# A four-layer graph network on one core: constants loaded by two queues, edge additions one step earlier, six gathers placed between the last powers

## The chip, the cores and the metric

The kernel runs on one core of a Trainium2 chip. The metric is the device time of one execution in microseconds (us), the median of several executions. The core has TensorE (PE, matrix products), VectorE (DVE), ScalarE (ACT), GpSimd (POOL) and SyncE (SP), which each run their own list of instructions in order and wait for each other on semaphores. SP issues plain transfers (DMAs), POOL issues the gathers and scatters by index.

## The reference

There are 50000 nodes with 128 features (`x`) and 12500 edges (`src`, `dst`, sorted by `dst`) with 128 features each. Four layers follow each other; every layer ends with a layer normalisation of `x + layer(x)`.

```python
# layer 0: GIN with a feed-forward block
xn = layernorm(x, g1, b1)
aggr = segment_sum(relu(xn[src] + edge_attr), dst)
h = relu(((1 + eps) * xn + aggr) @ Wg1 + bg1) @ Wg2 + bg2
x = x + h
x = x + gelu(layernorm(x, g2, b2) @ Wf1 + bf1) @ Wf2 + bf2
# layer 1: rst[src] += x[dst], i.e. a sum over edges that share a source
rst = (1 + eps) * x + segment_sum(x[dst], src)
# layer 2: GIN with batch normalisation over all nodes
h = ((1 + eps) * x + segment_sum(x[src], dst)) @ W1.T + b1
h = relu(batchnorm(h)); out = x + relu(h @ W2.T + b2)
# layer 3: attention over the edges of one dst
logits = sum(q[dst] * k[src]) / sqrt(128); alpha = softmax over the edges of dst
out = segment_sum(alpha * v[src], dst) + x @ Wskip + bskip
```

## The kernel before

Rows are worked in groups of G = 512 (128 partitions by R = 4 tiles). The nodes make NG = 98 groups, the edges EG = 25. The work has four stages, each a loop over steps that is software-pipelined over the engines: in step s an engine works on the group that has reached its part of the pipeline.

**Set-up.** SP (L435 to L436) issues 32 small transfers of weights, bias columns and three epsilons, all counted on `const_loaded`. Then (L438 to L447) it waits for POOL's memsets and writes the edge tables to device memory in 8 transfers, issues the loads of the first two groups of x (L456, L457), waits until the 8 table transfers have landed (L458) and reads the tables back in 3 transfers (`rows_i`). DVE waits for all constants (L1257), then for the tables (L1269), and turns them into index columns; the last one is `src_i` (L1288). POOL (L606) and ACT (L1032) wait for all of that. POOL's first instructions are the 4 gathers of source rows of unit 0.

**Stage 1, layer 0 and the additions of layer 1** (`Step`, s = 0 to 129). M = 123 groups go through it: 98 of nodes, then 25 of edges, which hold the rows that change because they are the destination of an edge. In step s, group s-2 is multiplied by Wg1 and Wg2, group s-3 goes through Wf1 and Gelu, group s-4 through Wf2, and group s-5 is put out. The variances of all four normalisations of a step form one batch on DVE (L1371 to L1381), and POOL raises them to the power -0.5 in two instructions (L657 for the inner normalisation, L663 for the rest). DVE's step ends with the factors that come of the second. In steps 0 to 49 POOL also issues two scatters into the table `newest` and on most steps two gathers of source rows. ACT writes the rows of an edge group ("own rows", L1120 to L1126, counted by `xA_made`) at the very end of its step, after the four Gelus.

The additions of layer 1 come in 25 rounds, k = 0 to 24, in reverse order of the edge groups. In round k DVE compares the sources of the group with each other (L1330, `same`), PE sums own rows of equal source into `pT1` (L891 to L895, in step `q.add`), DVE counts earlier duplicates and makes the target index of each row (L1442 to L1456), ACT copies the sums into one of two buffers (L1069, in step `q.put`), and POOL adds them to the table Y by 4 indirect transfers (L691). A round may start only when the round before has landed (L689), and ACT and DVE wait until the buffer of two rounds before has landed (L1068, L1455). SP loads the keys of a round a step ahead (L497 to L502). Round k is compared and summed in step k+104 and added in step k+105. After the last addition SP goes on to stage 2, which reads Y.

**Stage 2** (`Beat`) normalises the rows of layer 1 and gathers statistics of layer 2. **Stage 3** (`Step2`, s = 0 to 134) runs the products of layer 2, normalises, writes x of layer 2 to `table_c` (`c_xst` counts the stores) and, for nodes without edges, the output. It has 65 batches of two groups each, with one power each on POOL (L737); batches 62, 63 and 64 are the last three, in steps 128, 130 and 132.

**Stage 4** (`Step3`) is the attention over the edges, 28 steps. After stage 3 POOL waits for the stores to `table_c` (L751 to L754) and gathers six groups of source rows ahead, 24 indirect transfers (L761). In every step after that it has one small power, 4 gathers and 4 scatters to the output. PE's first work of the stage waits for the first four gathers.

Of the kernel before, what the change touches and what calls it, by code (L numbers as in the profile page):

```python
# [46 lines left out]
BATCHES = M + 4  # L47
GATHERED = 6
STEPS3 = EG + 3
UNITS = 2 * EG  # L50
# [76 lines left out]
class Step:  # L127


    def __init__(self, s):  # L130
        def stage(lag, last):
            return s - lag if 0 <= s - lag < last else None
        self.s = s
        self.new = stage(0, NG)
        self.turn = stage(1, NG)
        self.mid = stage(2, M)
        self.ffn = stage(3, M)
        self.tail = stage(4, M)
        self.out = stage(5, M)
        self.add = s - 6 - NG if 0 <= s - 6 - NG < EG else None  # L140
        self.put = s - 7 - NG if 0 <= s - 7 - NG < EG else None
        self.side = lambda lag: UNIT_AT.get(s - lag)
        self.width = 12 if s + 1 in UNIT_AT else 8 if s < NG else 4
# [19 lines left out]
def build(nc, a):  # L163
    ctx = ExitStack()
    with ctx:
# [86 lines left out]
        keys = at[:].rearrange("p b r d -> p b (r d)").bitcast(I32)  # L252
        sums_at = sb("sums_at", [P, 2, R], I32)
        spare_i = sb("spare_i", [P, R], I32)
# [91 lines left out]
        CONST = 16 * len(list(const_dmas()))  # L346

        POOL_CONST, ROWS_READY, SETUP_DVE, TABLES = 13, 14, 22, 16 * 11
        BN_COV, BN_QUAD, BN_VAR, BN_DONE = 4, 6, 10, 1
# [84 lines left out]
        def _(sp):  # L434
            for dst, src in const_dmas():  # L435
                sp.dma_start(dst, src).then_inc(const_loaded, 16)  # L436

            sp.wait_ge(pool_const, POOL_CONST)  # L438
            pad, zero = rows_i[0:1, 0:3, :].rearrange("a b c -> a (b c)"), rows_i[0:1, 3, :]
# [8 lines left out]

            def load(m):
                ge(sp, xh1_made, m - 2)  # L450
                ge(sp, xb_made, m - 2)
                ge(sp, xc_made, m - 2)
                row = LAST if m == NG - 1 else m * G
                sp.dma_start(xin3[m % 3], rows4(a["x"][row:row + G, :])).then_inc(x_loaded[m % 3], 16)

            load(0)  # L456
            load(1)  # L457
            sp.wait_ge(tables_written, 16 * 8)  # L458
# [22 lines left out]
            def step(q):  # L481
# [9 lines left out]
                for g in (2 * (q.s - 58), 2 * (q.s - 58) + 1):  # L491
                    if 0 <= g < NG:
# [93 lines left out]
        def _(pool):  # L586
# [46 lines left out]

            def step(q):
                s = q.s
                if 0 <= s - 1 < NG:
                    m = s - 1
                    pool.wait_ge(x_loaded[m % 3], 16 * (m // 3 + 1))
                    ge(pool, x1_made, m - 1)
                    POOL.tensor_tensor(xb_ring[m % 2], xin3[m % 3], bcast(bg2r), ALU.add).then_inc(xb_made, 1)  # L640

                for ahead in (3, 2):
# [5 lines left out]
                    if u is not None and u >= EG:  # L648
                        first = R * (2 * EG - 1 - u) + 2 * (3 - ahead)
                        for t in (first, first + 1):  # L650
                            dst_gather(t)

                if s < BATCHES:

# [26 lines left out]
                if q.put is not None:  # L681
# [8 lines left out]
                    for r in range(R):  # L690
                        POOL.indirect_dma_start(Y, bass.IndirectOffsetOnAxis(ap=sums_at[:, k % 2, r:r + 1], axis=0),  # L691
                                                sums2[k % 2][:, r, :], None, bounds_check=SPARE + G - 1,
                                                compute_op=ALU.add).then_inc(l1_added[k % 2], 16)
# [35 lines left out]
            inverse_root(bn[:, 5:6], bn[:, 4:5]).then_inc(bns["pw"], 1)  # L729

            def step2(q):
                if q.batch is not None:
# [17 lines left out]

            for k in range(3):  # L751
                pool.wait_ge(c_xst[k], XST[k])
            pool.wait_ge(c_turned, NG)
            pool.wait_ge(c_y, K2)  # L754

            def l3_gather(g):
                s, _ = l3_got(g)
                for r in range(R):
                    gather(xin6[g % GATHERED][:, r, :], xC, news_i[:, g * R + r:g * R + r + 1], s)

            for g in range(GATHERED):  # L761
                l3_gather(g)

# [265 lines left out]
        def _(act):  # L1029
            A = nc.scalar  # L1030
            act.wait_ge(const_loaded, CONST)
            act.wait_ge(setup_dve, SETUP_DVE)  # L1032
            act.wait_ge(pool_const, POOL_CONST)

# [5 lines left out]
            def step(q):  # L1040
# [60 lines left out]
                if ou is not None and ou < NG:  # L1101
                    act.wait_ge(ynm_made, s)
                    ge(act, y_stored[ou % 2], 16 * (ou // 2))
                    y_rows([0, 1])
                gelu(0)
                gelu(1)
# [12 lines left out]
                gelu(3)  # L1119
                if ou is not None and ou >= NG:  # L1120
                    act.wait_ge(nm_made, s)
                    b = (s - 1) % 2
                    for r in range(R):
                        last = A.activation(X[:, R * edge_of(ou) + r, :], ub[:, ou % 2, r, :], ACT.Identity,
                                            scale=rn[:, b, 0, r:r + 1], bias=rn[:, b, 1, r:r + 1])
                    last.then_inc(xA_made, 1)  # L1126

# [126 lines left out]
        def _(dve):  # L1254
# [51 lines left out]
            def step(q):  # L1306
# [131 lines left out]
                if q.add is not None:  # L1438
# [313 lines left out]
```

## Time and profile before

| | us |
|---|---|
| median of 3 executions (2599.42 to 2600.92) | 2600.87 |
| the profiled execution, its own time | 2598.2 |
| its span, first to last instruction | 2596.5 |
| PE busy (12335 matmuls) | 2196.4 (85%) |
| DVE busy | 2136.5 (82%) |
| POOL busy | 1967.3 (76%) |
| ACT busy | 1803.0 (69%) |

Times below are from the start of the span. The last instruction ends 1.7 us before the execution's own time. The busy shares are averages over stages with different limits: stage 1 runs to about 1385 us, stage 2 to about 1740, stage 3 to about 2268 and stage 4 to the end. Engines named with a q (SPq) are the issuing of transfers; an idle time in brackets is that of the engine just before the first instruction of the row, with what ended it.

### The profile page before, as it was taken

The page shows a single profiled execution, that of the slowest core. Times are in us where ns is not written, and L with a number is a line of the kernel's source. Part 1 is how long each engine was busy: PE and PEld are TensorE (multiplying, and loading weights), DVE is VectorE, ACT ScalarE, POOL GpSimd, SP SyncE. Part 2 cuts the span into 40 slices and gives each one's busy share as a digit, 9 for nine tenths or more (in the row PEclk, how much of TensorE's full clock was granted, in tenths as well). Part 3 has the DMA queues.
Part 4 walks back from the last instruction along what each step waited for, and adds up shares of the span by engine and source line. Part 5 has one row for each costly group of instructions (what it writes and reads, how often), then busy time and mean ns, then how long its engine had stood idle before and what let it go on. Part 6 is the DMA issues. An engine that isn't in the chain of part 4 may idle for free. (4 is left out here: it accounts for less than half of the span.)

```text
span 2596.5 us, 45332 instructions
## 1 busy us (share of the span) xinstructions
PE 2196.4 (85%) x12335; PEld 1579.7 (61%) x12335; DVE 2136.5 (82%) x7960; ACT 1803.0 (69%) x3724; POOL 1967.3 (76%) x1511
## 2 busy tenths in 40 slices
PE   3999999999999999999971366565899999688884
PEld 1777777777777777777761355442566776444442
DVE  3888888888888888888872599867899999868886
ACT  2888888888888887554531377763599999745453
POOL 5888888878888888477773477858877885478875
PEclk9999999999999999999985688877999999988887
DMA  3444433322222221133337766634556666411110
GB/s 74 101 113 113 124 104 90 94 66 71 63 72 64 71 65 55 36 44 43 48 41 206 212 197 194 203 96 130 171 193 212 223 222 203 146 44 36 40 37 25
DMA packets 289700, 281.77 MB, mean 109 GB/s; under 512 B 52606, under 2 KB 201454, under 8 KB 289449
## 3 DMA queue, kind: packets, MB, share of 16 engines
q1 hardware_dynamic: 246249, 234.17, 28.9%
q0 software_dynamic: 43200, 44.70, 9.5%
q8 instruction: 103, 1.69, 0.3%
q14 instruction: 148, 1.21, 0.2%
HBM read 137.89 MB, written 142.34 MB: 108 GB/s over the span
## 5 line engine op out<-in xcount | busy, mean ns | idle before, releaser
L609 POOL TENSOR_TENSOR rn<-chv,mhalf 128x4 f32<-128x4 f32 (+2 forms) x368 | 734.9, 2005 | 271.2 <-DVE chv L1381 100.7
L835 PEld LDWEIGHTS pm<-Wf,gT 128*128 128x128 f32 x3936 | 468.3, 192 | 57.8 <-issue 57.8
L835 PE MATMUL pm<-Wf,gT 128*128 128x128 f32 x3936 | 479.3, 275 | 0.0
L829 PE MATMUL pm3a<-w_n,Wf 128*128 128x512 f32 x492 | 260.6, 611 | 3.1 <-ACT w_n L1085 2.8
L829 PE MATMUL pm3b<-w_n,Wf 128*128 128x512 f32 x492 | 252.2, 594 | 0.0
L1049 ACT ACTIVATE gT<-pm3a,bf1c 128x512 f32<-128x512 f32 x246 | 167.2, 680 | 90.3 <-PE pm3a L829 90.3
L1049 ACT ACTIVATE gT<-pm3b,bf1c 128x512 f32<-128x512 f32 x246 | 167.9, 683 | 13.9 <-PE pm3b L829 5.6
L1053 ACT ACTIVATE oB<-ub,ynm 128x128 f32<-128x128 f32 x392 | 170.5, 486 | 0.0
L794 PE MATMUL pT<-ident,w_xh 128*128 128x128 f32 x932 | 142.8, 276 | 27.8 <-ACT w_xh L1079 14.4
L829 PEld LDWEIGHTS pm3b<-w_n,Wf 128*128 128x128 f32 x492 | 93.0, 190 | 118.9 <-issue 85.8
L794 PEld LDWEIGHTS pT<-ident,w_xh 128*128 128x128 f32 x932 | 112.4, 143 | 83.8 <-issue 64.4
L1079 ACT ACTIVATE w_xh<-xin,rn 128x128 f32<-128x128 f32 x264 | 108.8, 482 | 66.1 <-DVE rn L1434 59.8
L1085 ACT ACTIVATE w_n<-pT,cols 128x512 f32<-128x512 f32 x123 | 94.3, 767 | 74.0 <-PE pT L794 73.7
L1294 DVE BATCH_NORM_STATS2 st<-ub 128x6 f32<-128x128 f32 x652 | 141.6, 279 | 4.3
L1402 DVE TENSOR_SCALAR w_xh<-w_x,rn 128x128 f32<-128x128 f32 x492 | 137.3, 342 | 4.7 <-DVE rn L1396 0.3
L1294 DVE BATCH_NORM_STATS2 st<-w_x 128x6 f32<-128x128 f32 x616 | 134.2, 281 | 4.5
L612 POOL DMA_INDIRECT gr<-in_x_dram,src_i x100 | 98.8, 988 | 48.1 <-DVE src_i L1288 24.8
L800 PE MATMUL pm<-Wg,w_r 128*128 128x128 f32 x984 | 131.7, 277 | 2.4 <-ACT w_r L1073 2.3
L612 POOL DMA_INDIRECT news_i<-newest,src_i x100 | 110.8, 1108 | 23.9 <-issue 23.7
L1360 DVE TENSOR_TENSOR ub<-pm,s2b 128x512 f32<-128x512 f32 x123 | 84.6, 688 | 50.1 <-PE pm L835 50.0
L800 PEld LDWEIGHTS pm<-Wg,w_r 128*128 128x128 f32 x984 | 120.5, 193 | 6.0 <-ACT w_r L1073 5.9
L630 POOL DMA_INDIRECT newest<-pos_i,skip_or_dst x100 | 102.1, 1021 | 24.4 <-issue 24.4
(340 smaller groups left out, 6153.1 us busy)
## 6 DMA issues: line engine op xcount, KB each, us to landing
table_y<-oB SPq DMA_DIRECT2D x97, 256.0 KB
xin<-in_x_dram SPq DMA_DIRECT2D x66, 256.0 KB
table_c<-oA SPq DMA_DIRECT2D x65, 256.0 KB, 2.5
out_dram<-s2b SPq DMA_DIRECT2D x65, 256.0 KB
table_y<-X SPq DMA_DIRECT2D x51, 256.0 KB, 3.7
gT<-table_y SPq DMA_DIRECT2D x38, 256.0 KB, 4.5
xin<-table_b SPq DMA_DIRECT2D x34, 256.0 KB, 3.0
table_b<-s2b SPq DMA_DIRECT2D x33, 256.0 KB
```

Of the source, the lines that this page charges most:

```text
L609: return POOL.tensor_tensor(out, in_, mhalf[:, 0:in_.shape[-1]], ALU.pow)
L612: POOL.indirect_dma_start(dst, None, table, bass.IndirectOffsetOnAxis(ap=index, axis=0)).then_inc(s, 16)
L630: POOL.indirect_dma_start(newest, bass.IndirectOffsetOnAxis(ap=skip_or_dst[:, t:t + 1], axis=0), pos_i[:, t:t + 1], None, bounds_check=N - ...
L794: mm = pe.transpose(out[:, r * P:(r + 1) * P], src(r), ident[:])
L800: mm = pe.matmul(out[:, r * D:(r + 1) * D], lhs[:, r, :], rhs, start=True, stop=True)
L829: pe.matmul(pm3[c % 2][:], Wf1[:, c * P:(c + 1) * P], f(w["n2"][:]), start=True, stop=True).then_inc(mm3_done, 1)
L835: mm = pe.matmul(pm4[:, r * D:(r + 1) * D], gT[:, c, r * P:(r + 1) * P], Wf2[:, c, :], start=(c == 0 and r == 0), stop=(c == 3), skip_grou ...
L1049: A.activation(gT[:, c, :], pm3[c % 2][:], ACT.Gelu, bias=bf1c[:, c:c + 1]).then_inc(gelu_made, 1)
L1053: return A.activation(oB[:, ou % 2, r, :], ub[:, ou % 2, r, :], ACT.Identity, scale=ynm[:, (s - 1) % 2, 0, r:r + 1], bias=ynm[:, (s - 1) % ...
L1079: last = A.activation(w["xh1"][:, r, :], x[:, r, :], ACT.Identity, scale=rn[:, b, 0, 4 + r:5 + r], bias=rn[:, b, 1, 4 + r:5 + r])
L1294: last = V.bn_stats(to[:, r, :], src(r))
L1402: last = V.tensor_scalar(w["xh2"][:, r, :], w["x1"][:, r, :], rn[:, b, 0, 12 + r:13 + r], rn[:, b, 1, 12 + r:13 + r], ALU.mult, ALU.add)
```

## The change

Constants: ACT issues the first 24 of the 32 constant transfers (9 square weights and Wf2, 4 columns of bf1, 10 bias columns). SP issues the first two loads of x, then 6 constants, the 8 tables, then the last 2. ACT then runs one tiny Identity ahead of its waits. In step 0 of stage 1 POOL takes the two powers ahead of the four gathers.

Edge part: own rows on ACT go ahead of the Gelus. Sums, counts, copies, additions and keys move one step earlier (round k is summed in step k+103 and added in step k+104). There are three buffers for the sums and indices in place of two, so that ACT and DVE wait for the round three before. POOL's wait for the round just before stays.

Stage 4: the first six gathers go between the last three powers of stage 3: three behind that of batch 62, two behind 63, one behind 64. The waits for the stores move ahead of the first of them.

```diff
-        self.add = s - 6 - NG if 0 <= s - 6 - NG < EG else None
-        self.put = s - 7 - NG if 0 <= s - 7 - NG < EG else None
+        self.add = s - 5 - NG if 0 <= s - 5 - NG < EG else None
+        self.put = s - 6 - NG if 0 <= s - 6 - NG < EG else None
...
-        sums2 = [w["h"][:], w["xh1"][:]]
+        sums3 = [w["h"][:], w["xh1"][:], w["xhs"][:]]
...
         def _(sp):
-            for dst, src in const_dmas():
-                sp.dma_start(dst, src).then_inc(const_loaded, 16)
+            def constants(first, end):
+                for dst, src in list(const_dmas())[first:end]:
+                    sp.dma_start(dst, src).then_inc(const_loaded, 16)
+            load(0)
+            load(1)
+            constants(BY_ACT, BY_ACT + 6)
             sp.wait_ge(pool_const, POOL_CONST)
...
-            load(0)
-            load(1)
+            constants(BY_ACT + 6, None)
             sp.wait_ge(tables_written, 16 * 8)
...
-                k = q.s - 5 - NG
+                k = q.s - 4 - NG
...
+                if s > 0:
+                    unit_gathers(s)
                 if s < BATCHES:
...
                     inverse_root(rn[:, s % 2, 0, 0:q.width], vv[:, 0:q.width]).then_inc(powc, 1)
+                if s == 0:
+                    unit_gathers(s)
...
                     inverse_root(rn[:, i % 2, 0, :], vv[:]).then_inc(c_pow, 1)
+                    if i == BATCHES2 - 3:
+                        for k in range(3):
+                            pool.wait_ge(c_xst[k], XST[k])
+                        pool.wait_ge(c_turned, NG)
+                        pool.wait_ge(c_y, K2)
+                    if i >= BATCHES2 - 3:
+                        for tile in range((0, 3, 5)[i - BATCHES2 + 3], (3, 5, EARLY)[i - BATCHES2 + 3]):
+                            l3_tile(tile)
...
-            for g in range(GATHERED):
-                l3_gather(g)
+            for tile in range(EARLY, R * GATHERED):
+                l3_tile(tile)
...
         def _(act):
+            for dst, src in list(const_dmas())[0:BY_ACT]:
+                act.dma_start(dst, src).then_inc(const_loaded, 16)
+            act.wait_ge(pool_const, POOL_CONST)
+            A.activation(h_sums[:, 0, 0:1], fresh[:], ACT.Identity)
             act.wait_ge(const_loaded, CONST)
...
                     if k == 0:
                         act.wait_ge(mm1_done, NG)
                         act.wait_ge(t1_done, NG)
-                    ge(act, l1_added[k % 2], 16 * R * (k // 2))
-                    A.copy(f(sums2[k % 2]), pT1[:]).then_inc(l1["rows"], 1)
+                        act.wait_ge(te_done, UNITS)
+                    ge(act, l1_added[(k + 1) % 2], 16 * R * ((k - 1) // 2))
+                    A.copy(f(sums3[k % 3]), pT1[:]).then_inc(l1["rows"], 1)
...
+                if ou is not None and ou >= NG:
+                    act.wait_ge(nm_made, s)
...
+                    last.then_inc(xA_made, 1)
                 gelu(0)
                 gelu(1)
...
-                if ou is not None and ou >= NG:
-                    act.wait_ge(nm_made, s)
...
-                    last.then_inc(xA_made, 1)
...
-                    ge(dve, l1_added[k % 2], 16 * R * (k // 2))
-                    V.tensor_tensor(sums_at[:, k % 2, 0:R], sm[:, 4, :], own, ALU.add).then_inc(l1["idx"], 1)
+                    ge(dve, l1_added[(k + 1) % 2], 16 * R * ((k - 1) // 2))
+                    V.tensor_tensor(sums_at[:, k % 3, 0:R], sm[:, 4, :], own, ALU.add).then_inc(l1["idx"], 1)
```

## Rows read from the trace of the kernel before

**Rows 1.** Windows of stage 1: length, busy time of each engine (instructions), TensorE clock, DMA.

```profile
60.00:80.00 20.00, 20.00 (x121) 14.97 (x120) 14.44 (x53) 15.06 (x28) 16.79 (x14) 0.95 0.53 67
1230.00:1260.00 30.00, 29.52 (x177) 21.52 (x177) 26.81 (x107) 14.91 (x26) 22.60 (x17) 1.00 0.33 44
```

**Rows 2.** Timeline of SP's issues in the set-up: start, length, what, count.

```profile
0.80 0.87 SPq L436 DMA_DIRECT2D Wg<-in_L_gnn_Wg_dram  x2
...
15.07 0.91 SPq L436 DMA_DIRECT2D eps<-in_L_gnn_eps_dram  x2
...
19.92 0.93 SPq L454 DMA_DIRECT2D xin<-in_x_dram  x2
...
22.12 0.69 SPq L460 DMA_DIRECT2D rows_i<-dst_sorted  x2
```

**Rows 3.** Timeline of the other engines, 19 to 59 us.

```profile
19.89 0.15 DVE L1258 TENSOR_SCALAR k<-eps 128x1 f32<-128x1 f32 x1 [19.89 <-DMA eps<-in_L_gnn_eps_dram]
...
24.91 0.23 DVE L1270 CAST rows_f<-rows_i 100x128 f32<-100x128 int32 x1 [4.29 <-DMA rows_i<-src_sorted]
...
27.58 0.25 DVE L1288 TENSOR_SCALAR src_i<-pm 128x100 int32<-128x100 f32 x1
...
28.77 1.15 POOL L612 DMA_INDIRECT gr<-in_x_dram,src_i  x1 [24.84 <-DVE src_i L1288]
...
29.23 0.18 DVE L1381 SCALAR_TENSOR_TENSOR chv<-chm,chq 128x16 f32<-128x16 f32 x1
...
33.89 2.67 POOL L609 TENSOR_TENSOR rn<-chv,mhalf 128x4 f32<-128x4 f32 x2
...
52.66 2.88 POOL L609 TENSOR_TENSOR rn<-chv,mhalf 128x4 f32<-128x4 f32 x2
...
58.15 2.08 PE L829 MATMUL pm3a<-w_n,Wf 128*128 128x512 f32 x2 [1.71 <-ACT w_n L1085]
```

**Rows 4.** Timeline of the edge steps: POOL, DVE and ACT.

```profile
1094.13 2.36 POOL L609 TENSOR_TENSOR rn<-chv,mhalf 128x4 f32<-128x4 f32 x2 [9.62 <-DVE chv L1381]
...
1106.19 2.54 POOL L609 TENSOR_TENSOR rn<-chv,mhalf 128x4 f32<-128x4 f32 x2 [2.24 <-DVE chv L1381]
...
1075.55 0.82 DVE L1330 TENSOR_SCALAR xin<-at,src_f 128x512 f32<-128x512 int32 x2
...
1109.19 0.68 DVE L1442 CUSTOM_DVE_ANT_0 w_ms<-xin,w_ma 128x512 f32<-128x512 f32 x1
...
1111.51 0.16 DVE L1456 TENSOR_TENSOR sums_at<-sm,news_i 128x4 int32<-128x4 f32 x1
...
1245.90 0.69 ACT L1049 ACTIVATE gT<-pm3a,bf1c 128x512 f32<-128x512 f32 x1 [1.93 <-PE pm3a L829]
...
1249.25 1.64 ACT L1124 ACTIVATE X<-ub,rn 128x128 f32<-128x128 f32 x4
```

**Rows 5.** Timeline of the additions (first transfer of a round) and SP behind the last.

```profile
1314.57 1.64 POOL L691 DMA_INDIRECT table_y<-w_h,sums_at  x1
...
1325.43 1.64 POOL L691 DMA_INDIRECT table_y<-w_xh,sums_at  x1
...
1375.77 1.54 POOL L691 DMA_INDIRECT table_y<-w_h,sums_at  x1 [2.52 <-DMA table_y<-w_xh,sums_at]
...
1384.63 0.37 SPq L528 DMA_DIRECT2D w_xb<-table_y  x1
```

**Rows 6.** Timeline of the turn from stage 3 to stage 4.

```profile
2254.63 0.42 SPq L304 DMA_DIRECT2D table_c<-oA  x1
...
2260.99 2.90 POOL L609 TENSOR_TENSOR rn<-chv,mhalf 128x16 f32<-128x16 f32 x1 [2.31 <-DVE chv L1651]
...
2264.91 2.90 POOL L609 TENSOR_TENSOR rn<-chv,mhalf 128x16 f32<-128x16 f32 x1 [1.03 <-DVE chv L1651]
...
2274.30 0.94 POOL L612 DMA_INDIRECT xin<-table_c,news_i  x1 [0.30 <-issue]
...
2275.63 0.59 ACT L1217 COPY H<-pT 128x512 f32<-128x512 f32 x1 [5.93 <-PE pT L794]
```

More of the change, by code:

```diff
@@ L48 @@
 GATHERED = 6
+EARLY = 6
 STEPS3 = EG + 3
@@ L252, in build @@
         keys = at[:].rearrange("p b r d -> p b (r d)").bitcast(I32)
-        sums_at = sb("sums_at", [P, 2, R], I32)
+        sums_at = sb("sums_at", [P, 3, R], I32)
         spare_i = sb("spare_i", [P, R], I32)
@@ L346, in build @@
         CONST = 16 * len(list(const_dmas()))
+        BY_ACT = 24
         POOL_CONST, ROWS_READY, SETUP_DVE, TABLES = 13, 14, 22, 16 * 11
@@ L434, in _, with load @@
         def _(sp):
-            for dst, src in const_dmas():
-                sp.dma_start(dst, src).then_inc(const_loaded, 16)
+            def load(m):
+                ge(sp, xh1_made, m - 2)
+                ge(sp, xb_made, m - 2)
+                ge(sp, xc_made, m - 2)
+                row = LAST if m == NG - 1 else m * G
+                sp.dma_start(xin3[m % 3], rows4(a["x"][row:row + G, :])).then_inc(x_loaded[m % 3], 16)
+            def constants(first, end):
[4 more added lines that the diff above has]
+            constants(BY_ACT, BY_ACT + 6)
             sp.wait_ge(pool_const, POOL_CONST)
@@ L447, in _ @@
             sp.dma_start(newest.rearrange("(p r) o -> p (r o)", p=MAP_P), own_row).then_inc(tables_written, 16)
[L449 to L454, printed above, removed]
-            load(0)
-            load(1)
+            constants(BY_ACT + 6, None)
             sp.wait_ge(tables_written, 16 * 8)
@@ L632, in map_scatter, with unit_gathers @@
                                         oob_is_err=False).then_inc(map_put, 16)
[L634 to L640, printed above, removed]
+            def unit_gathers(s):
                 for ahead in (3, 2):
@@ L651, in step @@
                             dst_gather(t)
+            def step(q):
+                s = q.s
+                if 0 <= s - 1 < NG:
+                    m = s - 1
+                    pool.wait_ge(x_loaded[m % 3], 16 * (m // 3 + 1))
+                    ge(pool, x1_made, m - 1)
+                    POOL.tensor_tensor(xb_ring[m % 2], xin3[m % 3], bcast(bg2r), ALU.add).then_inc(xb_made, 1)
+                if s > 0:
+                    unit_gathers(s)
                 if s < BATCHES:
@@ L690, in step @@
                     for r in range(R):
-                        POOL.indirect_dma_start(Y, bass.IndirectOffsetOnAxis(ap=sums_at[:, k % 2, r:r + 1], axis=0),
-                                                sums2[k % 2][:, r, :], None, bounds_check=SPARE + G - 1,
+                        POOL.indirect_dma_start(Y, bass.IndirectOffsetOnAxis(ap=sums_at[:, k % 3, r:r + 1], axis=0),
+                                                sums3[k % 3][:, r, :], None, bounds_check=SPARE + G - 1,
                                                 compute_op=ALU.add).then_inc(l1_added[k % 2], 16)
@@ L729, in _, with l3_tile, l3_gather @@
             inverse_root(bn[:, 5:6], bn[:, 4:5]).then_inc(bns["pw"], 1)
+            def l3_tile(tile):
+                g, r = divmod(tile, R)
+                s, _ = l3_got(g)
+                gather(xin6[g % GATHERED][:, r, :], xC, news_i[:, tile:tile + 1], s)
+            def l3_gather(g):
+                for tile in range(R * g, R * g + R):
+                    l3_tile(tile)
             def step2(q):
@@ L749, in _ @@
                 step2(Step2(s))
[L751 to L759, printed above, removed]
-            for g in range(GATHERED):
-                l3_gather(g)
+            for tile in range(EARLY, R * GATHERED):
+                l3_tile(tile)
             def l3_step(q):
@@ L1030, in _ @@
             A = nc.scalar
+            for dst, src in list(const_dmas())[0:BY_ACT]:
+                act.dma_start(dst, src).then_inc(const_loaded, 16)
+            act.wait_ge(pool_const, POOL_CONST)
+            A.activation(h_sums[:, 0, 0:1], fresh[:], ACT.Identity)
             act.wait_ge(const_loaded, CONST)
             act.wait_ge(setup_dve, SETUP_DVE)
-            act.wait_ge(pool_const, POOL_CONST)
             def scale_rows(out, src, scale, bias):
@@ L1104, in step @@
                     y_rows([0, 1])
+                if ou is not None and ou >= NG:
+                    act.wait_ge(nm_made, s)
+                    b = (s - 1) % 2
+                    for r in range(R):
+                        last = A.activation(X[:, R * edge_of(ou) + r, :], ub[:, ou % 2, r, :], ACT.Identity,
+                                            scale=rn[:, b, 0, r:r + 1], bias=rn[:, b, 1, r:r + 1])
+                    last.then_inc(xA_made, 1)
                 gelu(0)
@@ L1119, in step @@
                 gelu(3)
-                if ou is not None and ou >= NG:
-                    act.wait_ge(nm_made, s)
[L1122 to L1125, printed above, removed]
-                    last.then_inc(xA_made, 1)
             for s in range(STEPS + 2):
```

## The prediction

> **What bounds the kernel now.** I read the page first (busy shares, the slices, the chain of waits), then windows of each stage, then the timelines of the four places that the change touches. The reader is to see that each place has a bound of its own.
>
> *Start.* The timeline shows SP issuing constants one by one, 32 of them from 0.80 to 15.98, or 0.474 each, then 8 tables and the two loads of x [rows 2]. The constants have landed at 19.89, 3.9 behind the end of their issue; the tables at 22.12, 2.25 behind theirs (about 19.87, just ahead of the loads of x). Reading the tables back takes from 22.12 to 24.91, and DVE makes `src_i` from 24.91 to 27.83 [rows 2, 3]. Until then PE, ACT and POOL have nothing to do. From 28.77 POOL is the bound for some three steps: four gathers, the two powers at 33.89, and at 52.66 the powers of step 2 stand in a row without idle time ahead of them; these release PE's first product with Wf1 at 58.15 [rows 3]. From there PE is full: 20.00 of 20 us in the window at 60 [rows 1]. So what the start gains, PE's whole node phase gains, up to what POOL's order takes back.
>
> *Edge steps.* Here DVE is the bound, not PE. PE's 29.52 of 30 us [rows 1] is a modelled end of pipelined matmuls, while DVE's 26.81 leaves 3.2 us in 2.5 steps, which is the wait for a power and a wait for its own statistics. A step takes 12.06 (1094.13 to 1106.19), and POOL waits 2.24 in it for DVE's variance [rows 4]. The addition work on DVE is 2.5 us for counts and index (1109.19 to 1111.67), and the compares: 0.82 for the two wide ones (896 columns together), for the two narrow ones (384 columns) some 0.4 [rows 4]. That makes 3.7 us a step.
>
> *End of the additions.* From 1325.43 to 1375.77 there are five rounds, 10.07 each: four issues and then the landing, as POOL's wait before the last round shows. Stage 2 starts at 1384.63, when the last round has landed [rows 5]. Nothing else is near the path there.
>
> *Turn to stage 4.* Powers 62, 63 and 64 on POOL, with 2.31 and 1.03 idle ahead of the last two, then 24 gathers, the sixth at 2274.30. ACT starts the stage at 2275.63 [rows 6].
>
> **The change part by part.** The sum is made against the profiled execution's own time, 2598.2 (its span is 2596.5), and then shifted to the median, 2600.87, which lies 2.7 higher.
>
> *1. Constants.* ACT's 24 issues at SP's pitch of 0.474 end at 12.2. The trace of before shows no issue on ACT. From below the price is 0.37 each, SP's issue of one load in stage 2 [rows 5], or 8.9 for 24, from above 1.25, POOL's pitch for a gather (1.15 in the row [rows 3]), which would make 30 us. I take SP's, since these are the same transfers. They land between 2.25 (the tables) and 3.9 (the constants, which queued behind three wide broadcasts) after the issue; the last ones on ACT are small columns, so 2.3: 14.5. SP issues 2 + 6 + 8 = 16 transfers by 8.4, the tables land at 10.7, and reading them back (2.8) ends at 13.5, earlier than the constants. More bytes now move at once, which may add a microsecond. DVE then has eight small instructions of at most 0.15 [rows 3], 1.2, and its 2.9 for the index: `src_i` at 18.6 instead of 27.83. Gain **9.2**. ACT's table load for Identity moves ahead of this wait and costs nothing: constants take longer. SP's own queue has nothing else waiting before 10.7; POOL's memsets are done before SP's wait.
>
> *2. Powers first.* The gathers could start 0.94 after `src_i` (28.77), the power only once the variance is there (29.41) [rows 3], so POOL, the bound of the fill, begins its list 0.65 later. The gathers of unit 0 land later, but their statistics are needed only for the powers of step 1, which stand behind POOL's scatters, an addition and two gathers. Earlier factors for x do not help, since POOL paces. Cost **0.6**; start in all **8.6**.
>
> *3. Own rows ahead of the Gelus.* ACT is idle for 1.93 before Gelu 0 and own rows take 1.64 [rows 4]: they fit, with 0.29 over. Cost nothing. If that cover is gone, the four Gelus, PE's Wf1 and Wf2 products and DVE's sums wait behind them.
>
> *4. Additions one step up.* The compares and counts now begin in step 103 and not 104, so one more step, bound by DVE, carries their 3.7; everything behind it on DVE and POOL is 3.7 later. But round k+1 stands where round k stood. Round 19 goes out at 1314.57 + 3.7 = 1318.3 instead of 1325.43, 7.1 earlier [rows 5]. The round behind it still hangs on a DVE step (10.86, the gap from 1314.57 to 1325.43) and the next lose a little to the power between: about 0.7 to 0.9. Five rounds at 10.07 are left, as before. Gain **6.2**. Bounds: 10.1 if the moved DVE work were hidden, about 3 if the tail pays it twice. SP's keys move a step up too and then stand ahead of the store of the last node group; one issue of 0.4, not waited for. The third buffer takes waits from ACT and DVE; the chain of landings stays, so nothing.
>
> *5. Gathers between powers.* The last store to `table_c` is issued at 2254.63 and should land by 2257.5, before power 62 ends (2260.99 - 2.31 = 2258.68) [rows 6]. Gathers step by 1.25 (five and the start between 2267.81 and 2274.30). Three gathers (3.5 and 0.2 to start) push power 63 from 2260.99 to 2262.4; it ends 2265.3, two gathers to 2267.7, power 64 to 2270.6 (2267.81 before). Behind power 63 wait DVE's next variance and ACT's output, behind power 64 the last output of stage 3. Tile 5 starts at 2270.8, 3.5 earlier. ACT's last output (1.65, as its own rows) is done at about 2272.5, 3.1 before its first copy of stage 4. POOL is busy through stage 4, so its lead lasts. Gain **3.2**. Bounds: 3.5 above; below nothing, if a late last power counts in full.
>
> Sum: 8.6 + 6.2 + 3.2 = 18.0. 2598.2 - 18.0 = 2580.2; at the median **2582.9**.
>
> The Trainium skill speaks against the first part. Its page "DMA: Bandwidth & Descriptors" (Issuing engines are not separate DMA queues) says that starting transfers from several engines saves only sequencer time, as they run on the same 16 DMA engines; here sequencer time is just what the rows show as the bound. "Perfetto Trace Analysis" (DMA Instruction — HWDGE) says that the block that makes descriptors is locked for one sequencer at a time; no row of before has two queues at work. By that the sum would be 9.4, as in rival A.
>
> **The rivals.**
> *A. The two queues issue in turn.* Then 24 + 18 = 42 issues at 0.474 stand before the last constant: 20.7, landed 23.0, `src_i` at 27.1. The gain of 0.7 is eaten by powers first. Total 9.4, time **2591.5**. For it: each issue takes 0.43 whatever its size, as a common unit would. Against it: nothing in the trace. 12 in 100.
> *B. The edge shift pays little*, since the DVE-bound step takes 3.7 and the rounds meet another wait in the tail (index, copy or own rows of the same step). Total about 13, time **2588**. 9 in 100.
> *C. Slower: own rows come late.* They need factors of POOL's second power. If they end x later than the trace shows, Gelu 0 moves by x - 0.29 in each of 25 steps, and PE and DVE with it. From x = 1.0 the whole gain is gone (25 × 0.72 = 18); at 1.5 the time is **2613**. Against it: the powers end some 2.5 us before ACT is free for them (2.54 long, at 1106.19 plus whole periods), and DVE leaves PE some slack. 4 in 100.
> *D. The change does not carry through*: the gain of the start is taken up by transfers that crowd each other, and that of stage 4 by POOL and DVE waiting in turn. Total 3 to 5, time **2597**. 5 in 100.
> The forecast itself: 70 in 100.
>
> **How the numbers follow.** The forecast's own spread is 2579 (all upper bounds that are near) to 2587. The range takes in A: 2577.5 to 2592.5. C, D and the far tails, some 15 in 100, are outside. About 0.2%, 5.2 us, is what can be told from no change. Forecast, A and B are faster by more; D is within; C is slower: 0.91, 0.05, 0.04.
>
> **What would show it.** Step 1: `src_i` near 18.6, and ACT's issues 0.43 long beside SP's of the same length; stretched to 0.9, A holds. Step 2: the first powers 1.6 behind `src_i`, PE's first Wf1 product 8.6 earlier, near 49.5. Step 3: own rows ending before Gelu 0, edge steps of 12.06 still. Step 4: stage 2 starting 14.8 earlier, at 1369.8, 6.2 of it new. Step 5: tile 5 some 18.3 earlier than 2274.30, near 2256. Wrong would be an edge step longer than 12.3, a start later than 22, or a first round that waits for the last store of the node groups.

## The result, and the profile after

| us | before | after |
|---|---|---|
| median of the executions | 2600.84 (4) | 2582.72 (4) |
| ratio, 95% interval | | 0.9933 [0.9915, 0.9950] |
| the profiled execution, its own time | 2598.2 | 2583.68 |
| its span | 2596.5 | 2581.9 |
| PE busy | 2196.4 (85%) | 2189.3 (85%) |
| DVE busy | 2136.5 (82%) | 2137.0 (83%) |

The work of the engines is nearly the same, the time between is less. The change is 0.67% faster, 18.1 us by the medians, 14.6 by the two profiled spans. The interval is as wide as the parts: 0.0035 of 2600 is 9 us. So every part below is read at a marker in the trace, and the times only check the sum.

**Start.** The timeline of the changed kernel, ACT's and SP's issues (start, length, what, count):

```profile
0.79 0.90 ACTq L1049 DMA_DIRECT2D Wg<-in_L_gnn_Wg_dram  x2
...
5.58 3.55 ACTq L1049 DMA_DIRECT2D bf1c<-in_L_gnn_bf_dram  x4
9.16 0.62 ACTq L1049 DMA_DIRECT2D cols<-in_L_gnn_g_dram  x1
...
13.68 0.45 ACTq L1049 DMA_DIRECT2D cols<-in_L_gnn_bk_dram  x1
14.17 1.28 ACT L1051 ACT_TABLE_LOAD   x1 [14.17 <-issue]
```

```profile
0.79 0.87 SPq L442 DMA_DIRECT2D xin<-in_x_dram  x2
...
4.08 0.43 SPq L446 DMA_DIRECT2D eps<-in_L_gnn_eps_gin_dram  x1
4.55 0.33 SPq L453 DMA_DIRECT2D dst_sorted<-rows_i  x1
...
6.29 1.18 SPq L456 DMA_DIRECT2D src_sorted<-in_src_dram  x1
...
8.91 0.99 SPq L446 DMA_DIRECT2D eps<-in_L_gnn_eps_dram  x2
13.22 0.69 SPq L465 DMA_DIRECT2D rows_i<-dst_sorted  x2
```

Both queues issue at once, at 0.45 and 0.43 each. ACT's four loads of `bf1c` are stretched, 3.55 instead of the 1.9 that four take, the one behind them takes 0.62, and beside them SP's issue of `src_sorted` takes 1.18 (0.72 before). ACT's last issue ends at 14.13. The same kernel's other engines:

```profile
16.37 0.15 DVE L1279 TENSOR_SCALAR k<-eps 128x1 f32<-128x1 f32 x1 [16.37 <-DMA cols<-in_L_gnn_bk_dram]
...
19.69 0.25 DVE L1309 TENSOR_SCALAR src_i<-pm 128x100 int32<-128x100 f32 x1
...
21.67 2.66 POOL L614 TENSOR_TENSOR rn<-chv,mhalf 128x4 f32<-128x4 f32 x2 [17.73 <-DVE chv L1402]
24.52 1.18 POOL L617 DMA_INDIRECT gr<-in_x_dram,src_i  x1 [0.19 <-issue]
...
51.17 2.08 PE L846 MATMUL pm3a<-w_n,Wf 128*128 128x512 f32 x2 [1.71 <-ACT w_n L1106]
```

The last constant lands at 16.37, and `src_i` is done at 19.94 instead of 27.83. Of these 7.9, 3.5 are the earlier landing (19.89 before), and 4.3 the wait of DVE for the read-back tables in [rows 3], which is gone: the tables no longer go out behind all the constants. POOL's powers at 21.67 have come ahead of its gathers. PE's first Wf1 product starts 6.98 earlier than in [rows 3], less than the 7.89 of `src_i`; it lasts 2.08 as before.

**Edge steps.** Timelines of the changed kernel, ACT then POOL:

```profile
1228.65 1.64 ACT L1130 ACTIVATE X<-ub,rn 128x128 f32<-128x128 f32 x4
1230.68 0.69 ACT L1069 ACTIVATE gT<-pm3a,bf1c 128x512 f32<-128x512 f32 x1 [0.39 <-PE pm3a L846]
...
1054.88 2.54 POOL L614 TENSOR_TENSOR rn<-chv,mhalf 128x4 f32<-128x4 f32 x2 [3.17 <-DVE chv L1402]
...
1066.45 2.37 POOL L614 TENSOR_TENSOR rn<-chv,mhalf 128x4 f32<-128x4 f32 x2 [9.03 <-DVE chv L1402]
...
1079.09 2.37 POOL L614 TENSOR_TENSOR rn<-chv,mhalf 128x4 f32<-128x4 f32 x2 [10.27 <-DVE chv L1402]
...
1091.51 2.54 POOL L614 TENSOR_TENSOR rn<-chv,mhalf 128x4 f32<-128x4 f32 x2 [2.60 <-DVE chv L1402]
...
1103.60 2.54 POOL L614 TENSOR_TENSOR rn<-chv,mhalf 128x4 f32<-128x4 f32 x2 [2.25 <-DVE chv L1402]
```

two of its DVE instructions:

```profile
1059.86 0.82 DVE L1351 TENSOR_SCALAR xin<-at,src_f 128x512 f32<-128x512 int32 x2 [0.49 <-issue]
...
1090.82 0.19 DVE L1392 TENSOR_TENSOR chd<-st 128x16 f32<-128x16 f32 x1 [0.66 <-DVE st L1315]
```

the same powers of the kernel before, up to the first of [rows 4]:

```profile
1062.01 2.54 POOL L609 TENSOR_TENSOR rn<-chv,mhalf 128x4 f32<-128x4 f32 x2 [3.18 <-DVE chv L1381]
...
1071.67 2.36 POOL L609 TENSOR_TENSOR rn<-chv,mhalf 128x4 f32<-128x4 f32 x2 [7.12 <-DVE chv L1381]
...
1082.14 2.37 POOL L609 TENSOR_TENSOR rn<-chv,mhalf 128x4 f32<-128x4 f32 x2 [8.10 <-DVE chv L1381]
```

and a window of the changed kernel (columns as in [rows 1]):

```profile
1215.00:1245.00 30.00, 29.27 (x176) 21.43 (x176) 26.74 (x107) 16.54 (x30) 22.50 (x15) 1.00 0.32 43
```

Own rows now fill the idle time ahead of Gelu 0, which was 1.93 in [rows 4] and is 0.39. The steady step is 12.09 (12.06 before), DVE busy 26.74 of 30 as before. From power to power the moved compares and counts show as steps 103 to 105 of 11.57, 12.64 and 12.42 where there were 9.66, 10.47 and 11.99: the lead of 7.13 at the power of 1054.88 is 2.62 at 1091.51, so DVE pays 4.5. The compares (1.31, from 1059.86) and the counts (2.39, in the step behind) are 3.7 of it; most of the rest is DVE standing idle, 0.49 ahead of the first compare and 0.66 instead of 0.30 ahead of the batch of variances at 1090.82. Then the additions, and SP behind the last:

```profile
1311.82 1.63 POOL L701 DMA_INDIRECT table_y<-w_xh,sums_at  x1
...
1363.34 1.54 POOL L701 DMA_INDIRECT table_y<-w_h,sums_at  x1 [2.65 <-DMA table_y<-w_xhs,sums_at]
...
1372.24 0.37 SPq L533 DMA_DIRECT2D w_xb<-table_y  x1
```

Against [rows 5] round 19 is 13.6 earlier and stage 2 12.4.

**Turn to stage 4.**

```profile
2241.77 0.42 SPq L305 DMA_DIRECT2D table_c<-oA  x1
...
2242.92 2.90 POOL L614 TENSOR_TENSOR rn<-chv,mhalf 128x16 f32<-128x16 f32 x1 [3.45 <-DVE chv L1672]
...
2254.96 2.94 POOL L614 TENSOR_TENSOR rn<-chv,mhalf 128x16 f32<-128x16 f32 x1
...
2258.09 1.02 POOL L617 DMA_INDIRECT xin<-table_c,news_i  x1 [0.19 <-issue]
...
2259.69 0.56 ACT L1238 COPY H<-pT 128x512 f32<-128x512 f32 x1
```

Tile 5 is 16.2 earlier than in [rows 6] and ACT's first copy 15.9, with stage 3's last store 12.9 earlier: 3.3 and 3.1 are new here. In this execution half of that is gone a few groups on. The timeline of the changed kernel's POOL:

```profile
2324.44 1.05 POOL L614 TENSOR_TENSOR r<-vin,mhalf 128x4 f32<-128x4 f32 x1
...
2327.01 1.95 POOL L617 DMA_INDIRECT gr<-table_c,news_i  x1 [0.30 <-issue]
...
2334.65 1.89 POOL L798 DMA_INDIRECT out_dram<-w_xb,skip_or_dst  x1 [0.31 <-issue]
2337.84 1.05 POOL L614 TENSOR_TENSOR r<-vin,mhalf 128x4 f32<-128x4 f32 x1
```

A gather takes 0.95 to 1.02 otherwise. This group took 13.40; in the kernel before it took 12.38, and most take 12.2. Whether that belongs to the change was the first thing to test.

### The profile page after: what moved, and what is told of

The parts are those of the page before. It is cut to its first block and busy times, and to the rows that moved or that the text cites. A ratio compares the mean times of both kernels' runs of the same rounds, so it can differ in the third digit from the quotient of the medians.

```text
span 2581.9 us, 45332 instructions
## 1 busy us (share of the span) xinstructions
PE 2189.3 (85%) x12335; PEld 1573.1 (61%) x12335; DVE 2137.0 (83%) x7960; ACT 1805.8 (70%) x3725; POOL 1970.4 (76%) x1511
## 5 line engine op out<-in xcount | busy, mean ns | idle before, releaser
L617 POOL DMA_INDIRECT X<-table_c_edges,dst_i x100 | 98.3, 983 | 27.5 <-issue 27.5
```

What stands on the lines that cost most here:

```text
L617: POOL.indirect_dma_start(dst, None, table, bass.IndirectOffsetOnAxis(ap=index, axis=0)).then_inc(s, 16)
```

## The experiments

Four kernels are the kernel before with one part of the change each; the diffs are those of the change.

**Constants by two queues alone** (own part of the diff, with ACT's Identity ahead; gathers first in step 0).

> The kernel before with one part of the change: the constants by two queues, the first two x loads ahead, and ScalarE's table load under the loads; in step 0 the gathers stay ahead of the powers. My theory (the two queues issue beside each other, and everything up to the first Wf1 matmul hangs on src_i): src_i at 19.7 (+-0.3) as in the changed kernel instead of 27.83, and TensorE's first Wf1 near 51.0 to 52.1 instead of 58.15; time 2593 to 2595 beside 2600.8, so 6 to 8 faster. Rival (the issues of the two queues go in turn, or the gain stays within the set-up): src_i past 22, under 4 faster. The theory falls if stage 2 starts less than 6 earlier than 1384.63.

Measured: 0.9968 [0.9956, 0.9980], 8.3 us. `src_i` begins at 19.90 (27.58 before), first Wf1 at 50.47, 7.7 earlier; stage 2 at 1375.65, 9.0 earlier. The first theory holds. The 1.3 more at stage 2 came behind the first Wf1: steps 3 to 4 took 9.76 instead of 11.18 in this execution (the table below).

**Powers first alone.**

> The kernel before with only the two powers of step 0 ahead of the four source gathers. Theory as predicted: costs 0.6 at the start, since the first gathers are issued some 5 later and the powers of step 1 or 2 are fixed by GpSimd's own queue: TensorE's first Wf1 between 58.15 (nothing) and 59.2; time 2600.8 to 2601.9. Rival (the edge of a chain through the first powers pays more than the gathers): Wf1 up to 2 earlier, 2599. Both are inside what the timing can tell from nothing, so the trace decides.

Measured: 1.0006 [0.9997, 1.0015]. First Wf1 at 58.83, 0.68 later; at step 5 the power is 1.72 later than before, the other 1.0 having come between steps 3 and 4. As predicted a cost, which the timing can't tell from nothing, and the 0.68 is the 0.6 of the prediction's second part.

**The edge part alone.**

> The kernel before with only the edge part: own rows ahead of the Gelus, sums and additions one step earlier, three buffers. Theory: the steps 101 to 104 pay 4.5 (powers of step 105 and on that much later than before), round 0 of the additions is some 8 earlier than a full step less those 4.5, and stage 2 starts at 1384.63 less 5.4 = 1379.2; time 2595.4 (+-2). Rival B of the prediction (the last additions don't come earlier, being bound by the chain of rounds): stage 2 at 1382 or later, time 2598 or more. Rival C (own rows late again): step of the edge groups over 12.3, slower than before.

Measured: 0.9977 [0.9968, 0.9986], 6.0 us. Stage 2 at 1378.84, 5.8 earlier; from step 105 the powers are 4.6 later against those of before than they were at step 5. Theory as written; B and C fall.

**The gathers alone.**

> The kernel before with only the six gathers of the last stage between the last three powers of the stage ahead of it. The prediction's 3.2: tile 5 gathered 3.4 earlier against its own stage 3 and ScalarE's first copy 3.1 earlier. In the changed kernel half of that was gone by the third small power of stage 4. Theory now: GpSimd issues gathers without a pause at the start of stage 4, so the lead stays as long as the issues keep their 1.25, and the loss of 1.3 was hiccups of single gathers (1.9 instead of 1.25) that strike in any execution: over a number of executions 2.5 to 3.2 faster, 2597.6 to 2598.3. Rival: stage 4 has a bound of its own (fetches of a group against a store or TensorE) that gives back half whatever the run: 1.5 faster, and the lead at the fourth small power is again 1.5 less than at the first.

Measured: 0.9985 [0.9976, 0.9994], 3.9 us. The lead over the kernel before, 3.09 at the first small power of stage 4, is 3.08 seven groups later and 3.06 at the last. So the lead lasts, and the rival falls. What the changed kernel lost is its own execution's: its lead is 2.27 at the first small power and 1.67 at the last.

The four sum to 16.6 by their ratios, the whole was 17.4 (0.9933): the timing shows no part eating another, but its intervals would hide a few us.

**Two buffers.** The changed kernel with

```
-        sums_at = sb("sums_at", [P, 3, R], I32)
+        sums_at = sb("sums_at", [P, 2, R], I32)
...
-                    ge(act, l1_added[(k + 1) % 2], 16 * R * ((k - 1) // 2))
-                    A.copy(f(sums3[k % 3]), pT1[:]).then_inc(l1["rows"], 1)
+                    ge(act, l1_added[k % 2], 16 * R * (k // 2))
+                    A.copy(f(sums3[k % 2]), pT1[:]).then_inc(l1["rows"], 1)
```

and the same for DVE's index and POOL's additions.

> The changed kernel with two buffers for the rows and the indices of the additions instead of three, and the waits that go with two; everything else as changed. Theory (the price of additions one step up is DVE's and ScalarE's time in steps 101 to 104; a third buffer only takes away a wait of ScalarE's copy for the round two ahead, seen as +0.17 and +0.35 in two steps of the kernel before): stage 2 at most 1.5 later than 1372.2, time 2582.7 to 2584.5. Rival (with the sums one step up, the copy and the index wait for the round two ahead in every step): edge steps 0.3 to 1.0 longer than 12.08, stage 2 at 1378 to 1392, time 2588 to 2603.

Measured: 0.9932 [0.9916, 0.9947] beside a kernel before of 2603.16 in the same rounds. From step 5 to stage 2 it takes 1296.01, the changed kernel 1296.51. The third buffer is worth nothing measurable.

**Own rows behind the Gelus again**, sums and additions one step up:

```
-                if ou is not None and ou >= NG:
-                    act.wait_ge(nm_made, s)
...
                 gelu(0)
                 gelu(1)
...
                 gelu(2)
                 gelu(3)
+                if ou is not None and ou >= NG:
+                    act.wait_ge(nm_made, s)
...
```

> The changed kernel with the edge groups' own rows behind the four Gelus again, where they stood before; sums and additions stay one step up. The prediction held that moving them ahead cost nothing, and that it is what lets the sums come a step earlier. Theory: own rows then end 3 to 4 later in their step, the sums of the same step are read late, and the edge steps of 12.08 grow to 13 to 15.5: time 2600 to 2645. Rival (the own rows are only wanted so late in the step that their place is free): steps stay at 12.1 and the time within 2 of 2582.7; then the move of the own rows was not needed.

Measured: 1.0154 [1.0138, 1.0170], slower than before. Timeline of this kernel, ACT, PE and DVE:

```profile
1214.29 0.69 ACT L1069 ACTIVATE gT<-pm3b,bf1c 128x512 f32<-128x512 f32 x1 [0.17 <-PE pm3b L846]
1214.87 1.64 ACT L1145 ACTIVATE X<-ub,rn 128x128 f32<-128x128 f32 x4
1216.56 1.67 PE L910 MATMUL pT<-X,xin 128*128 128x128 f32 x10 [2.31 <-ACT X L1145]
...
1220.40 0.59 ACT L1090 COPY w_xh<-pT 128x512 f32<-128x512 f32 x1 [3.89 <-PE pT L910]
...
1220.48 0.86 DVE L1351 TENSOR_SCALAR xin<-at,src_f 128x512 f32<-128x512 int32 x2 [1.80 <-PE pT L910]
```

PE stands still for 2.31 until the own rows are there, and ACT and DVE wait for PE's sums. The steps take 14.25, 14.25 and 15.9 mostly in turn, 14.8 in the mean of the 19 from the power of 1096.22 to that of 1376.59, instead of 12.09. The rows are from a long one. There the granted clock fell behind the idle time (0.50 in the window 1218 to 1220), and the first sums took 1.67; in the step ahead, after an idle time as long, it read 1.00 (1202 to 1204), and they took 1.38. Stage 2 is 63.0 later than in the changed kernel.

**Own rows ahead, alone**, in the kernel before (the two hunks that move them).

> The kernel before with only the own rows of the edge groups moved ahead of the four Gelus. The prediction costed this at nothing (0.29 beyond the idle time ahead of Gelu 0) where nothing else reads them early. Theory: edge steps stay at 12.07 to 12.4, stage 2 within 1.0 of 1384.6 but for the luck of step 4, time 2599 to 2602. Rival (Gelu 0 comes 1.6 later and TensorE's second matmul and DVE with it): steps of 13 or more, time over 2615.

Measured: 1.0003 [0.9993, 1.0012], stage 2 at 1384.42 (1384.63 before). The move costs nothing by itself and is worth 58 us (1.0154 less 0.9933) where the sums are early.

**Gathers first.** The changed kernel with step 0's gathers ahead of its powers:

```
-                if s > 0:
-                    unit_gathers(s)
+                unit_gathers(s)
...
-                if s == 0:
-                    unit_gathers(s)
```

> The changed kernel with the source gathers of step 0 ahead of its powers again, as before; constants by two queues stay. Theory: the powers of steps 1 and on come 0.7 earlier (36.11 becomes 35.4), since the powers first leave GpSimd idle for 1.6 us behind src_i: the time 0.7 to 1.0 shorter, 2581.7 to 2582.0, which the timing can't tell and the trace can (first Wf1 at 50.5 instead of 51.17; step 4 may differ by up to 2.5 with the granted clock of that stretch). Rival (powers first are worth what the change has them for): first Wf1 at 51.2 or later.

Measured: 0.9929 [0.9915, 0.9942], the same by the timing. The constants landed later (16.91), yet the powers of step 1 are at 35.75: 18.84 behind the landing instead of 19.74. First Wf1 at 50.80, 0.37 earlier in spite of the late landing. The theory holds: powers first cost 0.9 here.

**Rebalanced.** As that, with

```
-        BY_ACT = 24
+        BY_ACT = 20
...
-            constants(BY_ACT, BY_ACT + 6)
+            constants(BY_ACT, BY_ACT + 4)
...
-            constants(BY_ACT + 6, None)
+            constants(BY_ACT + 4, None)
```

> As the kernel with the gathers of step 0 first, and ScalarE issues 20 constants instead of 24, SyncE four ahead of the tables instead of six and eight behind them instead of two. In the changed kernel the last constant of ScalarE (issued at 13.68, landed 16.4) holds DVE's set-up, and SyncE stands idle from 9.9 to 13.2. Theory (each queue's own issues of 0.47 set when the last constant lands): ScalarE is done 1.9 earlier, DVE starts its set-up at 14.5 to 15.2 and src_i is at 18.0 to 18.6 instead of 19.7; first Wf1 1.1 to 1.7 ahead of that with the gathers first; time 2580.2 to 2581. Rival (the issues share something, so that more from SyncE slows ScalarE's by as much): DVE starts at 15.8 or later, nothing gained.

Measured: 0.9919 [0.9906, 0.9933]. ACT was done issuing at 10.66, 3.5 earlier, but DVE started at 16.69, waiting for an eps issued by 11.65. The start did not gain, as the rival had it; my theory failed.

**Eps first.** SP's order changed in that kernel:

```
-            constants(BY_ACT, BY_ACT + 4)
+            constants(29, None)
...
-            constants(BY_ACT + 4, None)
+            constants(26, 29)
+            constants(BY_ACT, 26)
```

> As the rebalanced kernel (ScalarE 20 constants, gathers of step 0 first), with SyncE's order changed: the three eps broadcasts right behind the x loads, then the tables, then the three row broadcasts and six columns. There the last thing to land was an eps, 5.0 behind its issue, while columns took 2.6 to 2.9. Theory (the last constant to land is the last issue plus its own way, and eps has the longest): DVE's set-up starts at 14.4 to 15.3 instead of 16.7, src_i at 17.7 to 18.5, first Wf1 at 49.2 to 49.8; time 2580.5 to 2582. Rival (landings wait for a shared backlog of the queues, whatever is last): DVE starts at 16.2 to 16.9 again and nothing changes.

Measured: 0.9935 [0.9922, 0.9949]. DVE started at 15.91, between the two expectations, released by a column whose issue began 4.3 before (SP's last, at 11.65), not 2.6 to 2.9. First Wf1 at 49.87, the earliest of all.

**x last.** The two x loads behind SP's constants in the kernel with eps first.

> As the kernel with eps first, and the two x loads (256 KB each) behind all constants of SyncE instead of ahead of them. In the changed kernel ScalarE's four bf1c issues took 3.2 to 3.6 instead of 1.9, with the transfers of x and the large weights under way. Theory (the issues wait for transfers under way, so fewer bytes early lets them go): bf1c in 1.9 to 2.1, ScalarE done by 10.4, DVE's set-up up to 0.5 earlier than with x first, src_i 17.3 to 18.3, and x itself still lands by 17 ahead of DVE's statistics. Rival (x landing late): DVE's first statistics wait for x past src_i, and the first powers come later by that wait.

Measured: 0.9947 [0.9934, 0.9961]. `bf1c` took 2.13 and ACT was done by 10.6, as in the kernel with eps first, which loads x first, so x did not stretch the issues. DVE started at 17.05, and then the tables were late, by a rival I had not named. Timeline of this kernel:

```profile
12.14 0.91 SPq L442 DMA_DIRECT2D xin<-in_x_dram  x2
13.09 0.74 SPq L466 DMA_DIRECT2D rows_i<-dst_sorted  x2
...
17.05 0.15 DVE L1277 TENSOR_SCALAR k<-eps 128x1 f32<-128x1 f32 x1 [17.05 <-DMA cols<-in_L_gnn_b_dram]
...
19.02 0.23 DVE L1289 CAST rows_f<-rows_i 100x128 f32<-100x128 int32 x1 [1.23 <-DMA rows_i<-src_sorted]
```

**Row broadcasts behind the tables** in the changed kernel; the two eps that stood behind the tables go ahead of them:

```
-            constants(BY_ACT, BY_ACT + 6)
+            constants(BY_ACT, 26)
+            constants(29, None)
...
-            constants(BY_ACT + 6, None)
+            constants(26, 29)
```

> The changed kernel with one thing altered: SyncE issues the three 64 KB broadcasts of a row (bg2r, bf2r, bsr) behind the tables instead of ahead of them; ScalarE keeps its 24 constants, the powers stay first. Seen so far: ScalarE's four bf1c issues took 3.2 to 3.6 in the four executions with the broadcasts ahead and 2.12 to 2.15 in the three with them behind, whether x was loaded first or last. Theory (those three transfers, not x and not the count of constants, stretch ScalarE's issues by the 1.3 to 1.4 that the prediction's first part lacks): bf1c in 2.1 to 2.2, ScalarE's last issue at 12.8 to 13.0 instead of 14.1, DVE's set-up at 15.1 to 15.7 instead of 16.4, src_i at 18.4 to 19.0, first Wf1 at 49.9 to 50.6; time 2581.5 to 2583, no different by the timing. Rival (the stretch comes with ScalarE's 24 constants or with the columns b and bv ahead): bf1c over 3 again. Second rival (the last landing waits for traffic whatever the issues do, as where x was last): bf1c 2.1 but DVE's set-up at 16.2 or later.

Measured: 0.9933 [0.9921, 0.9945]. Timeline of this kernel:

```profile
5.58 2.29 ACTq L1050 DMA_DIRECT2D bf1c<-in_L_gnn_bf_dram  x4
...
12.39 0.47 ACTq L1050 DMA_DIRECT2D cols<-in_L_gnn_bk_dram  x1
...
12.38 0.46 SPq L442 DMA_DIRECT2D w_hraw<-in_x_dram  x1
...
17.43 0.15 DVE L1280 TENSOR_SCALAR k<-eps 128x1 f32<-128x1 f32 x1 [17.43 <-DMA cols<-in_L_gnn_bk_dram]
```

The stretch is gone (2.29 instead of 3.55; 2.1 to 2.3 in all four kernels with those three broadcasts behind the tables, 3.2 to 3.7 in the five with them ahead), and SP's `src_sorted` takes 0.72 again. So the stretch comes with them; how they stretch an issue no run shows. ACT is done 1.3 earlier, and the last constant lands 1.1 later, 4.6 behind its issue. The second rival holds: here the end of the issues did not set the landing. SP's 256 KB loads for the next groups now go out beside ACT's last columns; in the changed kernel they follow from 14.72. That they are what delays the column was not tried by itself.

**Across the executions.** One profiled execution each; the marker for the edge is stage 2's start less step 5's power, that for stage 4 the last small power less power 62.

| kernel | constants landed | first Wf1 | steps 3 to 4 | edge | stage 4 |
|---|---|---|---|---|---|
| before | 19.89 | 58.15 | 11.18 | 1301.55 | 322.60 |
| powers alone | 19.87 | 58.83 | 12.24 | 1301.85 | 326.31 |
| edge alone | 19.86 | 58.35 | 10.69 | 1296.04 | 325.63 |
| gathers alone | 19.88 | 58.27 | 9.76 | 1301.70 | 319.54 |
| own rows alone | 19.87 | 58.27 | 10.90 | 1301.48 | 324.49 |
| constants alone | 16.59 | 50.47 | 9.76 | 1302.04 | 324.92 |
| after | 16.37 | 51.17 | 10.82 | 1296.51 | 320.93 |
| two buffers | 15.81 | 50.58 | 9.77 | 1296.01 | 319.24 |
| own rows last | 15.63 | 50.77 | 12.34 | 1358.37 | 321.25 |
| gathers first | 16.91 | 50.80 | 9.78 | 1295.73 | 319.46 |
| rebalanced | 16.69 | 50.69 | 12.30 | 1295.95 | 321.34 |
| eps first | 15.91 | 49.87 | 10.96 | 1295.88 | 321.16 |
| x last | 17.05 | 52.26 | 11.38 | 1295.95 | 321.08 |
| row broadcasts behind | 17.43 | 52.54 | 9.78 | 1300.63 | 322.10 |

The mean of the edge is 1301.7 over the five kernels without the part and 1296.0 over the seven with it (own rows last and the last row left out; in the last, DVE waited 3.46 at 92.23 for one load of keys): 5.7, and 5.0 in the two traces of before and after. Stage 4 has a mean of 324.8 over five without and 320.7 over nine with early gathers: 4.1, beside 3.9 by the timing. Of this, 2.9 is there at the first small power (53.3 behind power 62 in the mean of the five, 50.4 of the nine); the other 1.2 came behind it, where the best of either kind take 269.5 and 269.3 and the others up to 3.3 more. With five and nine executions that can be chance. The execution of before that was profiled was the best of its five, which is why the two traces showed only 1.7.

## Why the prediction was right

The forecast case came, with 2582.7 for 2582.9. That it came to 0.2 us is luck: the interval is 4.6 to either side, and the terms missed by more, 1.6 and 0.5 too high and 0.9 too low. The steps one by one:

1. *Constants: 9.2 predicted, 7.9 measured; mis-sized.* The step that failed is "ACT's 24 issues end at 12.2": they ended at 14.13, with `bf1c` at 3.55. Landing 2.3 behind was right (2.24, and 1.9 to 2.35 in the five executions with this set-up), and DVE took 3.6 instead of 4.1. But the sum "last issue plus 2.3" holds for this order of issues alone. Removing the stretch did not bring the landing forward (row broadcasts behind: 4.6 behind ACT's last issue; rebalanced: 5.0 behind SP's last eps), and in nine executions with two queues the landing was at 15.6 to 17.4, whether ACT was done at 10.6 or 14.6. The clause "More bytes now move at once, which may add a microsecond" would account for that, and I priced it at nothing; no run varies the bytes alone. The tables landed by 13.22, not 10.7, and still hid behind the constants.
   Rival A fell: the trace has ACT's and SP's issues side by side at 0.45 and 0.43. The Trainium skill's lock on the descriptor block, in "Perfetto Trace Analysis" (DMA Instruction — HWDGE), shows at most as the stretch of `bf1c`, 1.65 in this execution, with 0.46 on SP beside it. Its "DMA: Bandwidth & Descriptors" (Issuing engines are not separate DMA queues) says that transfers from all engines interleave on the same 16. The runs agree once the issues are split: moving 3.5 us of issuing away from ACT gained nothing. That the interleaving is the reason is not shown.
2. *Powers first: 0.6, measured 0.7 and 0.9 at the first Wf1.* Right in kind and nearly in size; the timing can't tell it from nothing. By the traces it is the one part that should go.
3. *Own rows: nothing.* Right alone, 1.0003. What the prediction left unsaid is how much hangs on it. C had the Gelus waiting for own rows; with own rows behind the Gelus it is PE's sums that wait for them, 2.31 a step, and a step costs 2.7 more.
4. *Additions: 6.2, measured 5.7.* DVE paid 4.5 to 4.6, not 3.7: its work was the 3.7, and the prediction had no term for the idle time around it. And the rounds behind the 19th lost 1.2 in all (13.6 to 12.4) where 0.7 to 0.9 was said. The third buffer was rightly costed at nothing; B fell.
5. *Gathers: 3.2, measured 3.1 in one kernel's traces, 3.9 by timing and 4.1 over fourteen executions.* The lead lasts. Up to the first small power its mean is 2.9; whether the 1.2 that came behind it, and lift it above the upper bound of 3.5, are chance stays open.

With the measured terms the sum is 7.0 at PE's first Wf1, 5.7 and 4.1: 16.8, and the timing said 17.4 with 4.6 to either side. The prediction's 18.0 is 1.2 high in its terms, which its interval can't tell. D fell: nothing was given back, except what the executions differ by.

## What to carry to other kernels

Splitting the issues brought the constants' landing forward by 3.6, and the tables no longer stood behind them; splitting further brought nothing. From there, ask what goes out beside the last small load and not only who issues it, and try that by itself, as was not done here. A move that costs nothing where it stands can be what another part of the same change lives on: price a part by taking it out of the whole as well as by adding it alone. Where a gain is under 0.3%, one pair of traces can misplace half of it: take the same marker over all executions at hand, and compare means.

## What the runs showed of the hardware

With one queue the constants landed at 19.86 to 19.89 in five executions; with two, five kernels with the very same set-up landed at 15.6 to 16.9, the earlier the sooner ACT's last issue ended (13.7 to 14.6). The set-up with two queues brought 3.6 us in the mean, and a spread of 1.3.

The pace of PE's first Wf1 products decides up to 2.6 us at the first full step, and the clock is the cause only where its record shows it. The windows of the kernel before (columns as in [rows 1]):

```profile
58.00:60.00 2.00, 1.85 (x2) 0.84 (x3) 1.81 (x8) 1.98 (x3) 1.83 (x3) 0.50 0.01 0
60.00:62.00 2.00, 2.00 (x5) 0.84 (x4) 2.00 (x7) 0.78 (x3) 1.68 (x3) 0.50 0.61 31
```

of the kernel with the gathers alone, whose program is the same up to here:

```profile
58.00:60.00 2.00, 1.73 (x4) 0.82 (x5) 1.81 (x9) 1.98 (x3) 1.82 (x3) 1.00 0.01 0
60.00:62.00 2.00, 2.00 (x12) 1.37 (x11) 2.00 (x7) 1.99 (x4) 1.67 (x3) 1.00 0.58 31
```

and of the kernel with own rows alone, again the same up to here:

```profile
58.00:60.00 2.00, 1.73 (x2) 0.84 (x3) 1.81 (x9) 1.98 (x3) 1.82 (x3) 1.00 0.01 0
```

At a granted 0.50, which is 1.2 GHz, two 512-column products take 2.08 in the kernel before; at 1.00, 2.4 GHz, they take 1.13 in the second, whose window from 60 holds 12 matmuls instead of 5, and step 4 comes 9.76 behind step 3 instead of 11.18. But the third kernel's pair also took 2.08, at a recorded 1.00. Of the eight executions whose first pair took 2.07 to 2.08 the record reads 0.50 beside it in two (before, x last) and 1.00 in six. So the low clock is shown for two and only likely for six. Where the pair took 2.07 to 2.08, steps 3 to 4 took 10.7 to 12.3; five of the six executions with 1.12 or 1.13 took 9.8, and in the sixth (eps first) the clock read 0.50 from 52 to 54. So what a small part is worth at the start, such as the 0.7 of powers first, is moved by more than its own size from one execution to the next, and the difference lasts to stage 2, as from step 5 on the kernels with the same additions take the same time within 0.8, but for the two left out above.
